# One accumulating transfer of 1 MB per state in place of two of 512 KB, and both gates in slot 1

## The diff under test

For each state there is one transfer of all four chunks (1 MB), on one semaphore, issued behind the second product. In front of each transfer stands a one-column operation, which the kernel before had only ahead of the last transfer of a group; the wait for the transfer of the state before stands behind the product. The scans of both halves wait for the whole transfer out of their buffer (the wait stands at the scan of each half). The gates of both halves wait for the whole last transfer and stand in slot 1, the first ahead of the second product of state 0 and the second behind it, ahead of the transfer of state 0. The first product of state s closes the slot, as before.

```diff
--- before.py
+++ after.py
@@ -126,7 +126,7 @@
         b_ready, exp_done, dbu_done, scan_done = map(sem, ["b_ready", "exp_done", "dbu_done", "scan_done"])
         hp_done, c_row, c_stored = map(sem, ["hp_done", "c_row", "c_stored"])
         c_loaded = [sem(f"c_loaded{i}") for i in range(2)]
-        y_moved = [sem(f"y_moved{i}") for i in range(2)]
+        y_moved = sem("y_moved")
 
         ln_summed = [sem(f"ln_summed{i}") for i in range(3)]
         ln_centre = [sem(f"ln_centre{i}") for i in range(3)]
@@ -717,7 +717,7 @@
                     i = DS * k + s
                     if c % 2 == 0:
                         if not (first(k, 1) and s < 2):
-                            dve.wait_ge(y_moved[c // 2], 16 * (i - 1))
+                            dve.wait_ge(y_moved, 16 * (i - 1))
                         dve.wait_ge(exp_done, 2 * i + 1 + c // 2)
                     dve.wait_ge(dbu_done, DC * i + c + 1)
                     dve.tensor_tensor_scan(hbuf[s % 2][:, c, :], da[s % 2][:, c, :], dbu_ps[:, c % 2, :], 0.0,
@@ -842,38 +842,35 @@
                     c = c_s[s % 2][:, :].unsqueeze(1).to_broadcast([P, 2, G])
                     pool.tensor_tensor(h, h, c, ALU.mult).then_inc(hp_done, 1)
 
-                def may_add(g, s, half):
+                def gate(half):
+                    y, z = yacc[1 - par][:, two(half), :], zs[:, two(half), :]
+                    pool.wait_ge(y_moved, 16 * DS * (f + 1))
+                    pool.wait_ge(zs_ready, DC * f + 2 * half + 2)
+                    pool.tensor_tensor(y, y, z, ALU.mult).then_inc(gated, 1)
+
+                def add(g, into, s):
                     i = DS * g + s
-                    pool.wait_ge(hp_done, 2 * i + 1 + half)
-                    if s == 0 and half == 0:
+                    pool.wait_ge(hp_done, 2 * i + 2)
+                    if s == 0:
                         pool.wait_ge(skip_ready, g + 1)
-                    if s > 0:
-                        pool.wait_ge(y_moved[half], 16 * i)
-
-                def add(into, s, half):
-                    y, h = into[:, two(half), :], hbuf[s % 2][:, two(half), :]
-                    pool.dma_start(y, h, accum_op=ALU.add).then_inc(y_moved[half], 16)
+                    else:
+                        pool.wait_ge(y_moved, 16 * i)
+                    pool.tensor_tensor(half_bn[:, 0:1], consts[:, 0, 0:1], consts[:, 0, 0:1], ALU.add)
+                    pool.dma_start(into[:, :, :], hbuf[s % 2][:, :, :], accum_op=ALU.add).then_inc(y_moved, 16)
 
                 for s in range(DS):
                     half = s % 2
                     if mix and s == 0:
-                        may_add(f, DS - 1, 0)
                         product(f, DS - 1, 1)
-                        add(yacc[1 - par], DS - 1, 0)
-                        may_add(f, DS - 1, 1)
-                        pool.tensor_tensor(half_bn[:, 0:1], consts[:, 0, 0:1], consts[:, 0, 0:1], ALU.add)
-                        add(yacc[1 - par], DS - 1, 1)
-                        if scan:
-                            product(k, 0, 0)
-                    if mix and s in (0, 1):
-                        y, z = yacc[1 - par][:, two(half), :], zs[:, two(half), :]
-                        pool.wait_ge(y_moved[half], 16 * DS * (f + 1))
-                        pool.wait_ge(zs_ready, DC * f + 2 * half + 2)
-                        pool.tensor_tensor(y, y, z, ALU.mult).then_inc(gated, 1)
+                        add(f, yacc[1 - par], DS - 1)
+                    if mix and s == 1:
+                        gate(0)
                     if scan and s > 0:
-                        may_add(k, s - 1, 0)
                         product(k, s - 1, 1)
-                        add(yacc[par], s - 1, 0)
+                    if mix and s == 1:
+                        gate(1)
+                    if scan and s > 0:
+                        add(k, yacc[par], s - 1)
                     gamma, beta = (row[:, c:c + DM].unsqueeze(1).to_broadcast([P, TILES, DM])
                                    for c in (R_GAMMA, R_BETA))
                     if mix and s == 4:
@@ -900,12 +897,8 @@
                         scale_and_bias(LN_O, f)
                     if ahead and s == 14:
                         scale_and_bias(LN_C, k + 2)
-                    if scan and s > 0:
-                        may_add(k, s - 1, 1)
+                    if scan:
                         product(k, s, 0)
-                        add(yacc[par], s - 1, 1)
-                    elif scan and not mix:
-                        product(k, 0, 0)
                     if mix and s == 9:
                         scale_and_bias(LN_T, f)
```

## The computation

```python
def step(h, inps):                       # per channel d of 512, state s of 16, over T = 128
    dt_t, B_t, C_t, u_t = inps
    dA = jnp.exp(dt_t[..., None] * A)
    h = h * dA + dt_t[..., None] * B_t[:, None, :] * u_t[..., None]
    y = jnp.einsum('bds,bs->bd', h, C_t)
    return (h, y)
...
y = ys.transpose(1, 0, 2) + u * D_param
y = y * jax.nn.silu(z)
return y @ W_out.T
...
x = x + layernorm(mamba(layernorm(x)))   # (2, 128, 64, 256)
t = t + ffn(layernorm(t))                # 8 experts, weighted by a softmax
```

## The kernel as it stood

| | |
|---|---|
| device time, median of 3 runs | 5278.6 us (5268.57 to 5278.98) |
| the profiled execution's own time | 5276.08 us |
| its span in the trace | 5274.2 us |
| busy: PE, DVE, ACT, POOL | 4201.9 (80%), 4395.6 (83%), 3565.5 (68%), 4127.3 us (78%) |
| chain that ended last | DMA 36%, issue 20%, POOL 17%, PE 12%, ACT 9%, DVE 6% |
| POOL product `hbuf` (L843) | 1024 of 2486 ns; 598.8 us idle before it, 419.9 us of that ended by the DMA `yacc<-hbuf` |
| DVE scan into `hbuf` (L723) | 2048 of 1204 ns; 430.0 us idle before it, 417.3 us ended by that DMA |
| POOL issue of the DMA (L855) | 1024 of 1005 ns |
| DVE multiply into `dbu_ps` (L713) | 2048 of 684 ns |
| DMA queue of these transfers | 1024 of 512 KB, 51.8% of 16 engines' span |
| mean granted TensorE clock | 0.918 |

### One profiled run, no edit

The page is one execution under the profiler, slowest core; times in us unless marked ns, Lnnn a source line. Parts: engine busy times, 40 slices in busy tenths (PEclk is TensorE's granted clock), DMA queues, the critical chain, the costliest instruction groups (busy, mean ns, idle before and its releaser), DMA issues.

```text
span 5274.2 us, 54554 instructions
## 1 busy us (share of the span) xinstructions
PE 4201.9 (80%) x13184; PEld 2440.0 (46%) x13184; DVE 4395.6 (83%) x5290; ACT 3565.5 (68%) x6434; POOL 4127.3 (78%) x2776
## 2 busy tenths in 40 slices
PE   3258888888888888888888888888888788888789
PEld 1124444444444454444444444444544454444455
DVE  4888888888888888888888888888888888888861
ACT  4566766777666776666776766777676677676653
POOL 3888788888788888787888787888788888888860
PEclk7669999999999999999999999999999999999999
DMA  4666666666667666666666667666676766666650
GB/s 116 146 146 138 150 144 148 143 141 144 143 143 152 144 137 145 142 146 148 144 137 141 145 147 148 146 136 147 144 150 142 149 141 147 137 149 141 148 118 8
DMA packets 253445, 735.74 MB, mean 139 GB/s; under 512 B 30240, under 2 KB 30512, under 8 KB 252528
## 3 DMA queue, kind: packets, MB, share of 16 engines
q0 software_dynamic: 147456, 536.94, 51.8%
q1 hardware_dynamic: 105584, 194.39, 13.2%
HBM read 176.52 MB, written 17.83 MB: 37 GB/s over the span
## 4 chain that ended last, share of the span: by engine, by line
DMA 36%; issue 20%; POOL 17%; PE 12%; ACT 9%; DVE 6%; POOLq 1%; SPq 0%; DVEq 0%; ACTq 0%
DMA yacc<-hbuf 36%; POOL hbuf L843 10%; PE f_ps L268 4%; DVE hbuf L723 3%; POOL yacc L855 2%; ACT da L481 2%; PE r_ps L310 2%; PE f_ps L302 2%; DVE dtu L699 2%; PE r_ps L321 1%; ACT h L521 1%; POOL ln_scale L828 1%; POOL zs L894 1%; DVE dbu_ps L713 1%; PE r_ps L386 1%
## 5 line engine op out<-in xcount | busy, mean ns | idle before, releaser
L843 POOL TENSOR_TENSOR hbuf<-hbuf,c_s 128x1024 f32<-128x1024 f32 x1024 | 2546.1, 2486 | 598.8 <-DMA yacc<-hbuf 419.9
L723 DVE TENSOR_TENSOR_SCAN hbuf<-da,dbu_ps 128x512 f32<-128x512 f32 x2048 | 2382.1, 1204 | 430.0 <-DMA yacc<-hbuf 417.3
L713 DVE TENSOR_TENSOR dbu_ps<-dtu,b_ps 128x512 f32<-128x512 f32 x2048 | 1309.9, 684 | 88.9 <-PE b_ps L263 60.2
L481 ACT ACTIVATE da<-dt,vec 128x508 f32<-128x508 f32 x2048 | 1343.4, 707 | 44.7 <-DVE hbuf L723 37.5
L521 ACT ACTIVATE h<-f_ps,bn 128x512 f32<-128x512 f32 x1024 | 787.8, 769 | 770.2 <-PE f_ps L268 767.6
L268 PE MATMUL f_ps<-h,w_s 128*128 128x512 f32 x2048 | 1020.2, 636 | 61.0 <-ACT h L521 57.9
L268 PE MATMUL f_ps<-t_t,w_s 128*128 128x512 f32 x2048 | 995.2, 618 | 90.1 <-DVE t_acc L681 89.1
L302 PE MATMUL f_ps<-wo_s,h 128*128 128x256 f32 x4096 | 1034.1, 381 | 0.9 <-ACT h L521 0.9
L855 POOL DMA_DIRECT2D yacc<-hbuf x1024 | 1027.8, 1005 | 4.3 <-issue 3.5
L321 PE MATMUL r_ps<-x_t,w_in_s 128*128 128x512 f32 x1024 | 592.4, 708 | 341.7 <-DVE dtu L699 180.0
L302 PEld LDWEIGHTS f_ps<-wo_s,h 128*128 128x128 f32 x4096 | 740.1, 191 | 204.7 <-issue 124.9
(11 more groups left out here) (88 smaller groups left out, 3710.2 us busy)
## 6 DMA issues: line engine op xcount, KB each, us to landing
yacc<-hbuf POOLq DMA_DIRECT2D x1024, 512.0 KB, 6.1
c_s<-c_hbm SPq DMA_DIRECT2D x512, 256.0 KB, 3.6
x_in<-in_x SPq DMA_DIRECT2D x32, 512.0 KB, 7.2
t_acc<-in_x SPq DMA_DIRECT2D x32, 512.0 KB, 7.2
out_y<-t_acc SPq DMA_DIRECT2D x32, 512.0 KB, 7.0
w_s<-in_w SPq DMA_DIRECT2D x2, 2048.0 KB, 9.9
wo_s<-in_wo SPq DMA_DIRECT2D x1, 2048.0 KB, 16.6
w_in_s<-in_w_in SPq DMA_DIRECT2D x1, 1024.0 KB
```

The costliest lines, as they stand in the source:

```text
L481: ins = act.activation(by_time(da[s % 2][:, d, :], 1), by_time(dt[par][:, d, :], 1), ACT.Exp, scale=a_neg[:, d, s:s + 1])
L713: dve.tensor_tensor(dbu_ps[:, c % 2, :], dtu[par][:, c, :], b_ps[s % 2][:, :], ALU.mult).then_inc(dbu_done, 1)
L723: dve.tensor_tensor_scan(hbuf[s % 2][:, c, :], da[s % 2][:, c, :], dbu_ps[:, c % 2, :], 0.0, ALU.mult, ALU.add).then_inc(scan_done, 1)
L843: pool.tensor_tensor(h, h, c, ALU.mult).then_inc(hp_done, 1)
```

## Expected

It took a loop through the accumulating transfers and GpSimd as the bound. With the loops level, 30 to 60 us more at the group's turn gave 5310 us, range 5190 to 5420, slower at 0.54.

## Timing with the edit

Slower: a run takes 2.8% more time than it did.

The kernel after took 5422.97 us (median of 4 runs, 5418.66 to 5427.1), the kernel before on the same chips 5273.59 us: 149 us more, a ratio of 1.0282 with a 95% interval of 1.0266 to 1.0297. The span of the profiled execution rose from 5274.2 to 5416.6 us, at a mean granted TensorE clock of 0.908 (0.918 before).

The account below looks back on a forecast made before the run.

Parts of the forecast that it names:

- the group's turn: Between first-half issues at the change of group: some 15.5 us against 13.4, over 31 groups +30 to +60 us.
- The loop through the transfer and GpSimd: GpSimd's wait for a landing, product and next issue: 9.1 and 8.6 us a state, forecast to take 7.5 to 9.2.
- the landing of 1 MB: Time for the doubled accumulating transfer to land: estimated 7.1 to 8.8 us, against a 6.1 us median for 512 KB.
- The second loop, through the two buffers: Transfer, VectorE's scans and multiplies, product and issue: 8.4 to 9.6 us a state against 8.7 before, nearly level.
- GpSimd saves 0.6 us an issue and pays 0.4 for the small operation: On GpSimd, each state: one issue fewer saves 0.6 us, the small operation costs 0.4 us.

## Review

### Why the prediction was wrong

The kernel became 149 us slower, 2.8%. I had forecast 5310 us with a range up to 5420. The direction was the likelier of the two, but it was forecast for the sake of the group's turn, which cost nothing, so there it was luck; the size was not met.

**The main cause.** With one transfer of 1 MB, VectorE can't scan into the first half of a buffer before both halves have landed. Three comparisons show that this is costly:

- Added alone to the kernel before, this wait made it 444 us slower (5718.7 us), and VectorE waited 883.9 us for transfers in place of 417.3. The mean granted clock of TensorE was 0.879 there, and what that adds is part of the 444 us.
- In the form of the new kernel with two transfers of 512 KB, a semaphore for each half brought 154 us back (5518.6 to 5364.3 us), and VectorE waited 283.0 us for transfers in place of 474.2. Of this, 3.9 us a group came back at the turn, where the gates, which then wait for their own half too, have a share; 2.4 us came back in slot 7, where no gate stands; 2.9 us were lost again in slots 12 to 15.
- With the small operations of the second cause freed in both kernels, the new one is still 91 us slower than the old (5368.2 against 5277.3 us), and VectorE waits 550.1 us for transfers against 414.8.

All else that the change does is, with this wait in place, a gain of 296 us (5718.7 to 5423.0), which covers two thirds of it. In the form with one transfer the wait can't be taken away, so its share of the 149 us there isn't measured by itself. The 91 us also hold what the small operation ahead of each issue costs, which wasn't tried.

**The second cause.** GpSimd's two products of neighbouring slots now run back to back, with no issue between them, and a VectorE operation that needs a second operand from SBUF doesn't get in between: one of 128x16, the subtraction in the router, took 4430 ns in place of 1184, and 182 ns once its logits lay in PSUM. With that one edit the new kernel took 5368.2 us, 55 us less, while the kernel before didn't change (5277.3 us). The Trainium skill (SBUF — State Buffer, "SBUF: two separate sides") states that VectorE, with two SBUF inputs, and GpSimd share a pair of ports which one instruction holds to its end while the other engine is blocked. The trace agrees, and here two products in a row held it: an operation that started 0.5 us into the first product ended with the second one, after 4.51 us, with a product at 2.4 us.

Point by point:

- *The loop through the transfer and GpSimd, 8.7 us a state, loses the product's 2.3 us and gains the longer landing.* The mechanism held: GpSimd's products waited 419.9 us for transfers before and not at all after, the small operation ahead of the issue waits 282.2 us for them instead, and the transfer's share of the chain that ended last fell from 36% to 15%. I had put the landing of 1 MB at 7.1 to 8.8 us; it measured 7.7 in the median and 6.8 at least.
- *The second loop, through the two buffers, takes 8.4 to 9.6 us a state, against 8.7 before nearly level.* This is the step that failed. Outside the turn (14 of 16 steps, groups 4 to 27) the first transfers of two states are issued 9.61 us apart before and 9.95 after: 0.34 us a state, and over 14 states and 31 groups that is the loss. The 8.7 us stands in no row, and a range of 8.4 to 9.6 us a state is over 600 us wide in 512 states, so "nearly level" could not carry a forecast to within 110 us. What the loop left out: the kernel isn't in a steady state. VectorE comes to three places in a group (states 2, 8 and 11) with its work done, and there it now waits 4.0, 4.1 and 3.0 us for the landing of both halves. Before, in the same states, both halves together, it waited 2.9, 1.1 and 0.3; it also waited 2.1 us in state 7 and 4.2 in states 12 and 13, which is gone now. The waits of a group add up to about the same, 12.7 us before and 13.0 after, because VectorE comes later to states 12 and 13 and is then held up in its small operations; with the logits in PSUM it waits 3.6 us in state 13 again. I counted the doubled landing in a loop and not the first half's early release, which was lost. Added alone, in the order of the kernel before, that wait is worth 444 us.
- *GpSimd saves 0.6 us an issue and pays 0.4 for the small operation.* The saving is smaller in the time than on GpSimd: issued as two transfers at the same place, the new kernel took 96 us more, 0.19 us for each of 512 states, and that holds the later landing of the second half and a longer hold of the router's subtraction (5572 ns in place of 4430) as well. The small operation costs 0.6 us from the product's end to the issue where nothing else is waited for; before, the issue came at the product's end. What that is worth wasn't tried by itself.
- *The group's turn costs 2 us more, 30 to 60 us in all.* It doesn't: slots 0 and 1 take 21.9 us in both kernels. With the gates put back to their old places the new kernel took 5542.2 us, so their move is a gain of 119 us beside a 1 MB transfer. The chain that I added up (the transfer, both gates and a product) came out near the estimate of 15.5 us: from the first issue for state 15 to that for state 0 it is 15.1 us, against 13.8 before. But the next step, to the issue for state 1, is 7.9 us in place of 9.3, as its wait stands behind the product, and wins all of it back; I had counted on a part. Put back, the gates let the transfer of state 0 go out together with the load of the next residual, and its last packet ended 10.6 us behind its issue in place of 7.3.
- *Nothing in the prediction* spoke of VectorE's small operations: they were put at nothing, without a reason, and 55 us hang on them. The subtraction in the router took 1.18 us for 16 elements a partition in the kernel before. That mean was already seven times its shortest execution in the same trace (174 ns), and that could have been read ahead of the change.

### What to carry to other kernels

Merging two transfers merges their semaphores: before counting the issue that is saved, ask who waits for the first half, and whether that engine arrives early anywhere in the cycle; an average over a steady loop doesn't show it. Where two loops come out nearly level, multiply the width of the estimate by the number of rounds before calling the time level. Where GpSimd's long operations come to stand back to back, look through VectorE's small operations with two inputs in SBUF, and give them one operand in PSUM. An operation whose mean is many times that of its like is waiting, though the profile counts it as busy.

### What was not expected of the hardware

- A small VectorE operation isn't let in between two GpSimd products in a row: 4430 ns on average beside products of 2.4 us, 5572 in the kernel with two transfers issued ahead of them. One `tensor_scalar` with a single tensor input in SBUF waited as well (up to 5021 ns for 8 elements a partition), while `tensor_reduce` on the same data, started 0.3 us into the same product, took 170 ns.
- The accumulating transfer of 1 MB in SBUF lands at best 6.8 us behind its issue and one of 512 KB 4.4 us: 2.4 us for the second 512 KB, as an estimate from these two 218 GB/s. The Trainium skill (DMA: Bandwidth & Descriptors, "Anatomy of one DMA — SWDGE (gpsimd) path") gives 2.0 us plus the bytes at 436 GB/s, by which 1 MB would take 4.4 us, an estimate from its figures; the transfers here add to their target and took longer, and the measurement decides.
- A 1 MB transfer and a load of 512 KB issued with it slow each other: the load of the residual landed in 8.5 us in place of 4.5, the transfer's last packet ended at 10.6 in place of 7.3.
